# Decoder layer with 8 routed experts: the second product of each expert in fp32 matmuls instead of two fp16 halves

## The diff under test

The second weight of each expert is no longer staged and split. A DMA of 2 x 128 x 1024 fp32 for each expert (`load_second_weights`) puts it straight into the bytes that its two fp16 halves held. The 16 `split_high` and 16 `split_low` of these pieces are gone, and the orders of all engines are rewritten to match. `down` is one fp32 matmul for each of the 8 chunks, with the gelu's fp32 result as the stationary operand and 256 columns of W2 moving. `split_hidden` is gone; `weigh` has two operations instead of three. The order of `up` and `down` on TensorE stays.

```diff
 # TensorE
             def down(u, f, e):
-                at = W2_AT + f * 2 * D
-                o = bank[6 + u]
-                mm(o[:, 0:2 * D], ah[:, u, f, :], weights(e, at, 2 * D), start=(f == 0), stop=(f == FC - 1),
-                   skip_group_check=True)
-                last = mm(o[:, 0:D], al[:, u, f, :], weights(e, at, D), start=False, stop=(f == FC - 1),
-                          skip_group_check=True)
+                w2 = w_bytes[:, bass.ds(e + 2 * (W2_AT + f * 2 * D), 4 * D)].bitcast(F32)
+                last = mm(bank[6 + u][:, 0:D], act[:, u, f, :], w2, start=(f == 0), stop=(f == FC - 1))
...
-                        pe.wait_ge(v_al, n * 2 - 1)
+                        pe.wait_ge(a_g, n * 2 - 1)
...
+                if n == 1:
+                    pe.wait_ge(w2_ld, 16 * E)
 # DMA queue
+                elif u == "load_second_weights":
+                    if b == 5:
+                        for i in range(H // 2):
+                            sp.wait_ge(r_mv[i], B * 32)
+                    if b == 4:
+                        sp.wait_ge(pe_t[0], B * (H // 2))
+                    if b == 6:
+                        sp.wait_ge(pe_xc, B * 4)
+                        sp.wait_ge(pe_t[1], B * (H // 2))
+                    if b == 7:
+                        sp.wait_ge(pe_pv[0], B * 4)
+                        sp.wait_ge(pe_pv[1], B * 4)
+                    second = w_sb[:, bass.ds(b * EW2 + W2_AT, 4 * PIECE)].bitcast(F32).rearrange("p (j n) -> p j n", j=2)
+                    sp.dma_start(second, w_pieces[:, b * PIECES + DC:b * PIECES + 2 * DC, :]).then_inc(w2_ld, 16)
 # VectorE
-            def split_hidden(n, u, half):
-                dve.wait_ge(a_g, n * 2 + half + 1)
-                at = slice(4 * half, 4 * half + 4)
-                nc.vector.tensor_copy(ah[:, u, at, :], act[:, u, at, :]).then_inc(v_ah, 1)
-                dve.wait_ge(v_ah, n * 2 + half + 1)
-                nc.vector.tensor_tensor(al[:, u, at, :], act[:, u, at, :], ah[:, u, at, :], ALU.subtract).then_inc(v_al, 1)
...
-                nc.vector.scalar_tensor_tensor(yb[u], bank[6 + u][:, 0:D], 1.0 / W_SCALE,
-                                               b2_sb[:, bass.ds(e * D, D)], ALU.mult, ALU.add).then_inc(v_yt, 1)
-                dve.wait_ge(v_yt, n * 2 + 1)
-                nc.vector.scalar_tensor_tensor(yb[u], bank[6 + u][:, D:2 * D], 1.0 / W_SCALE, yb[u],
-                                               ALU.mult, ALU.add).then_inc(v_yt, 1)
-                dve.wait_ge(v_yt, n * 2 + 2)
+                nc.vector.tensor_tensor(yb[u], bank[6 + u][:, 0:D], b2_sb[:, bass.ds(e * D, D)], ALU.add).then_inc(v_yt, 1)
+                dve.wait_ge(v_yt, n + 1)
                 nc.vector.tensor_scalar(yb[u], yb[u], slot_w[:, bass.ds(n, 1)], None, ALU.mult).then_inc(v_y, 1)
```

More of the change, by code:

```diff
@@ L123 @@
 SCALAR_ORDER = """
[L124 to L143, removed]
+ph0.0 xt.0 ph1.0 sq.0 qc.0 wh0.0 xt.1 ph2.0 wh1.0 mk.0 ca0.0 ca1.0 ct0.0 ct1.0 sq.1 xt.2 qc.1 mc0.0 mc1.0 mc2.0 cx.0
@@ new lines @@
+ca2.0 mc3.0 mc4.0 ca3.0 mc5.0 mc6.0 mc7.0 xt.3 va.0 ca0.1 ca1.1 ct0.1 vc.0 sq.2 qc.2 wh0.1 ct1.1 se0.0 se1.0 se2.0
+ca2.1 ca3.1 se3.0 se4.0 wh1.1 sv0.0 se5.0 se6.0 se7.0 sv1.0 sv2.0 sv3.0 xt.4 ca0.2 ca1.2 ca2.2 sb.0 va.1 ca3.2 sq.3
+ct0.2 qc.3 se0.1 se1.1 ss.0 ct1.2 se2.1 se3.1 st0.0 st1.0 st2.0 se4.1 st3.0 se5.1 sv0.1 wh0.2 se6.1 se7.1 sv1.1 sv2.1
+sv3.1 ca0.3 ca1.3 cx.1 wh1.2 sb.1 va.2 xt.5 ce0.0 ce1.0 ce2.0 ce3.0 ct0.3 cv0.0 ce4.0 sq.4 ss.1 qc.4 ce5.0 ce6.0 cv1.0
+cv2.0 ce7.0 ca2.3 st0.1 st1.1 cv3.0 ca3.3 st2.1 st3.1 se0.2 se1.2 se2.2 vc.1 sv0.2 se3.2 cb.0 ct1.3 cx.2 sv1.2 se4.2
@@ new lines @@
+wh0.3 se5.2 se6.2 se7.2 ca0.4 sv2.2 ce0.1 sv3.2 ce1.1 ce2.1 ce3.1 ca1.4 sb.2 va.3 ce4.1 cv0.1 x2.0 ce5.1 ss.2 ct0.4
+sq.5 ce6.1 qc.5 ce7.1 cv1.1 st0.2 cv2.1 st1.2 wh1.3 xt.6 ca2.4 vc.2 cv3.1 se0.3 se1.3 se2.3 se3.3 ct1.4 st2.2 st3.2
+ca3.4 cb.1 se4.3 sv0.3 sv1.3 se5.3 se6.3 se7.3 sv2.3 ce0.2 cx.3 sv3.3 ce1.2 ce2.2 sb.3 x2.1 cv0.2 ca0.5 ca1.5 va.4
+ce3.2 sq.6 ce4.2 ce5.2 cv1.2 ce6.2 ce7.2 qc.6 ss.3 ct0.5 ct1.5 se0.4 se1.4 cv2.2 st0.3 st1.3 cv3.2 ca2.5 st2.3 xt.7
+sv0.4 se2.4 ca3.5 se3.4 se4.4 se5.4 st3.3 cb.2 sv1.4 sv2.4 ca0.6 ca1.6 vc.3 se6.4 se7.4 ce0.3 ce1.3 sv3.4 cv0.3 cx.4
@@ new lines @@
+ca2.6 ce2.3 sb.4 va.5 x2.2 sq.7 ce3.3 ce4.3 ct0.6 ce5.3 ss.4 qc.7 ce6.3 cv1.3 st0.4 st1.4 st2.4 ce7.3 ca3.6 cv2.3
+cv3.3 st3.4 se0.5 se1.5 se2.5 vc.4 se3.5 sv0.5 se4.5 cb.3 ct1.6 sv1.5 ca0.7 ca1.7 se5.5 se6.5 se7.5 sv2.5 ce0.4 sv3.5
+cx.5 ca2.7 ce1.4 ce2.4 sb.5 ce3.4 ca3.7 ce4.4 ce5.4 cv0.4 ce6.4 ss.5 x2.3 ce7.4 va.6 cv1.4 st0.5 st1.5 st2.5 cv2.4
+cv3.4 ct0.7 vc.5 ct1.7 se0.6 se1.6 se2.6 se3.6 sv0.6 st3.5 cb.4 wh0.4 wh1.4 sv1.6 se4.6 se5.6 se6.6 se7.6 sv2.6 ce0.5
+sv3.6 ce1.5 va.7 cx.6 sb.6 ce2.5 ce3.5 cv0.5 ce4.5 ce5.5 cv1.5 ce6.5 ss.6 ce7.5 cv2.5 x2.4 st0.6 st1.6 st2.6 vc.6
@@ L144 @@
+se0.7 cv3.5 se1.7 se2.7 st3.6 cb.5 se3.7 sv0.7 wh0.5 wh1.5 se4.7 se5.7 sv1.7 se6.7 se7.7 sv2.7 wh0.6 sv3.7 wh1.6 cx.7
+sb.7 ce0.6 ce1.6 ce2.6 gx.4 cv0.6 ce3.6 ce4.6 ce5.6 ss.7 cv1.6 ce6.6 ce7.6 st0.7 cv2.6 st1.7 cv3.6 x2.5 st2.7 st3.7
+vc.7 gw0.4 gw1.4 cb.6 gw2.4 ce0.7 ce1.7 ce2.7 ce3.7 cv0.7 ce4.7 ce5.7 ce6.7 ce7.7 cv1.7 gw3.4 cv2.7 cv3.7 wh0.7 cb.7
+x2.6 gw4.4 wh1.7 x2.7 fh.4
 """
 VECTOR_ORDER = """
-pl0.0 pl1.0 kv.0 la.0 wl0.0 ro0.0 ro1.0 ro2.0 kt.0 pl2.0 ro3.0 wl1.0 ct0.0 ct1.0 kv.1 wl2.0 la.1 kt.1 ro0.1 ro1.1
@@ L147 @@
[L147 to L161, removed]
@@ L162 @@
-wl2.6 cs.6 lg.5 wl3.6 gh3.4 ge.4 co.7 gS2.4 wl0.7 gh4.4 wl1.7 gS3.4 cw.7 gS4.4 cl.7 gR.4 cs.7 lg.6 wl2.7 wl3.7 lg.7
-fl.4
+pl0.0 pl1.0 kv.0 la.0 wl0.0 ro0.0 ro1.0 ro2.0 kt.0 pl2.0 ro3.0 wl1.0 ct0.0 ct1.0 kv.1 la.1 kt.1 ro0.1 ro1.1 ro2.1
+ro3.1 sm0.0 sm1.0 sm2.0 sm3.0 sm4.0 sm5.0 sm6.0 sm7.0 sn.0 kv.2 sc.0 ct0.1 la.2 wl0.1 ct1.1 ro0.2 ro1.2 sm0.1 ro2.2
+sm1.1 sm2.1 wl1.1 ro3.2 sm3.1 sm4.1 kt.2 so.0 sm5.1 sm6.1 sm7.1 sn.1 sw.0 sc.1 sl.0 kv.3 ct0.2 ss.0 la.3 ct1.2 ro0.3
+ro1.3 cm0.0 cm1.0 ro2.3 cm2.0 cm3.0 sm0.2 wl0.2 cm4.0 cm5.0 cm6.0 cm7.0 so.1 sm1.2 cn.0 sm2.2 cc.0 ro3.3 sm3.2 kt.3
@@ new lines @@
+sw.1 sl.1 sm4.2 ss.1 sm5.2 kv.4 sm6.2 la.4 wl1.2 ct0.3 sm7.2 sn.2 ro0.4 ro1.4 cm0.1 cm1.1 sc.2 co.0 ro2.4 cm2.1 cm3.1
+cm4.1 cm5.1 ct1.3 cm6.1 cw.0 cm7.1 ro3.4 cn.1 cl.0 cc.1 sm0.3 cs.0 sm1.3 so.2 kt.4 wl0.3 sm2.3 sw.2 sl.2 sm3.3 ss.2
+sm4.3 sm5.3 lg.0 sm6.3 ct0.4 kv.5 sm7.3 la.5 sn.3 sc.3 cm0.2 cm1.2 cm2.2 cm3.2 wl1.3 ro0.5 ro1.5 ro2.5 ct1.4 co.1
+cm4.2 sm0.4 cm5.2 cm6.2 cm7.2 cn.2 cw.1 cc.2 kt.5 sm1.4 cl.1 sm2.4 ro3.5 cs.1 so.3 sm3.4 sm4.4 sm5.4 sm6.4 sw.3 sm7.4
+sn.4 lg.1 sl.3 ss.3 kv.6 sc.4 la.6 ct0.5 ct1.5 ro0.6 cm0.3 cm1.3 cm2.3 cm3.3 ro1.6 ro2.6 sm0.5 co.2 cm4.3 cm5.3 cm6.3
@@ new lines @@
+cm7.3 cn.3 cc.3 ro3.6 cw.2 kt.6 cl.2 sm1.5 sm2.5 so.4 sm3.5 cs.2 sm4.5 sm5.5 kv.7 sw.4 sl.4 lg.2 ss.4 sm6.5 ct0.6
+sm7.5 la.7 sn.5 ro0.7 ro1.7 ro2.7 sc.5 cm0.4 cm1.4 co.3 cm2.4 cm3.4 ro3.7 cm4.4 cm5.4 cm6.4 cm7.4 ct1.6 cw.3 cn.4 cl.3
+cc.4 sm0.6 sm1.6 sm2.6 so.5 kt.7 cs.3 sw.5 sl.5 sm3.6 ss.5 sm4.6 sm5.6 sm6.6 sm7.6 sn.6 sc.6 lg.3 cm0.5 cm1.5 cm2.5
+ct0.7 ct1.7 cm3.5 co.4 cm4.5 cm5.5 cm6.5 cm7.5 wl0.4 cn.5 cw.4 cl.4 cc.5 sm0.7 sm1.7 sm2.7 so.6 sm3.7 wl1.4 sw.6 cs.4
+sl.6 sm4.7 ss.6 sm5.7 sm6.7 sm7.7 sn.7 sc.7 cm0.6 cm1.6 cm2.6 co.5 cm3.6 cm4.6 cm5.6 wl0.5 cw.5 cl.5 wl1.5 cs.5 cm6.6
@@ L164 @@
+cm7.6 cn.6 cc.6 wl0.6 so.7 wl1.6 sw.7 lg.4 sl.7 g1.4 ss.7 g2.4 g3.4 cm0.7 cm1.7 cm2.7 co.6 gh0.4 cm3.7 cm4.7 cm5.7
+gh1.4 gS0.4 cm6.7 cm7.7 gh2.4 cn.7 cc.7 cw.6 gS1.4 cl.6 cs.6 lg.5 gh3.4 ge.4 co.7 gS2.4 gh4.4 wl0.7 gS3.4 cw.7 gS4.4
+cl.7 gR.4 cs.7 lg.6 wl1.7 lg.7 fl.4
 """
@@ L175 @@
 SYNC_ORDER = """
[L176 to L184, removed]
+rl0.0 rl1.0 x.0 w0.0 rl2.0 w1.0 c.0 rl3.0 x.1 rl4.0 x.2 v.0 mv0.0 mv1.0 r.0 mv2.0 mv3.0 w0.1 mv4.0 mv5.0 mv6.0 mv7.0
+x.3 mc0.1 mc1.1 mv0.1 w1.1 mc2.1 mv1.1 v.1 x.4 mv2.1 mv3.1 mv4.1 mc3.1 mc4.1 mc5.1 mv5.1 mv6.1 mc6.1 mc7.1 mv7.1 mc0.2
+mc1.2 w0.2 mv0.2 mv1.2 mv2.2 mv3.2 mc2.2 mc3.2 mc4.2 r.1 c.1 x.5 mv4.2 w1.2 v.2 mv5.2 mc5.2 mc6.2 mv6.2 r.2 mv7.2
+mc7.2 w0.3 mv0.3 mv1.3 c.2 mc0.3 mc1.3 mc2.3 mc3.3 mv2.3 mv3.3 w1.3 mv4.3 mv5.3 mv6.3 mv7.3 mc4.3 mc5.3 mc6.3 x.6 s.0
+r.3 mc7.3 v.3 mc0.4 mv0.4 mc1.4 c.3 mv1.4 mv2.4 mv3.4 mc2.4 mc3.4 mc4.4 mc5.4 mv4.4 mv5.4 x.7 mv6.4 mv7.4 mc6.4 mc7.4
+w0.4 mc0.5 s.1 r.4 mv0.5 mv1.5 mc1.5 mc2.5 mv2.5 mv3.5 mv4.5 mc3.5 mc4.5 c.4 mv5.5 mc5.5 s.2 mc6.5 mc7.5 mv6.5 mv7.5
+mc0.6 mv0.6 mv1.6 mv2.6 mv3.6 mv4.6 mc1.6 mc2.6 c.5 mv5.6 mc3.6 mc4.6 mv6.6 mc5.6 r.5 mc6.6 mv7.6 mc7.6 mc0.7 w1.4
+mv0.7 mc1.7 mv1.7 s.3 mc2.7 mc3.7 c.6 mv2.7 mv3.7 r.6 mv4.7 mv5.7 mc4.7 mc5.7 mv6.7 mv7.7 mc6.7 mc7.7 r.7 w0.5 w1.5
+s.4 w0.6 w1.6 c.7 s.5 v.5 v.4 s.6 w0.7 w1.7 v.6 v.7 s.7
 """
@@ L197 @@
 LATE_T = NT - SEEN * TT
-LATE = [(5, 0), (5, 1), (5, 2), (5, 3), (6, 0), (6, 1), (4, 0), (4, 1), (4, 2), (4, 3), (7, 3), (6, 2), (6, 3), (7, 0), (7, 1), (7, 2)]
+LATE = [5, 6, 4, 7]
 def pairs_in_turn():
@@ L256, in piece_parts @@
         def piece_parts(e, j):
[L258 to L265, removed]
+            return [w_sb[:, bass.ds(e * EW2 + (a * DC * F + j * F), F)] for a in range(2)]
```

(104 more changed lines are left out.)

## The computation

```python
topk_probs, topk_idx = jax.lax.top_k(gate_probs, TOP_K)          # 2 of 8
...
h = jnp.einsum('bsd,edf->bsef', x, W1) + b1                      # 256 -> 1024
h = jax.nn.gelu(h, approximate=False)
y = jnp.einsum('bsef,efd->bsed', h, W2) + b2                     # 1024 -> 256
return jnp.einsum('bsed,bse->bsd', y, weights)
```

## The kernel as it stood

| | |
|---|---|
| time, median of 3 runs | 670.7 us (666.0 to 673.32) |
| span of the profiled execution | 664.9 us, first to last instruction |
| busy share of the span | PE 88%, PEld 65%, DVE 78%, ACT 61%, POOL 45% |
| `down`, high part times both halves of W2, line 1810 | 312 matmuls, 109.7 us busy, mean 379 ns |
| `down`, low part times high half, line 1812 | 312 matmuls, 85.1 us busy, mean 273 ns |
| chain that ended last | PE 62%, issue 13%, DVE 12%, POOL 6%, ACT 4% |

### Its profile

How to read it: one execution, slowest core, us unless ns; L and a number is a source line. 1 busy time by engine, 2 the same in 40 slices (tenths; PEclk the granted TensorE clock), 3 DMA queues, 4 the chain that set the end, 5 groups by cost and what they waited for, 6 DMA issues and landing times.

```text
span 664.9 us, 21311 instructions
## 1 busy us (share of the span) xinstructions
PE 586.4 (88%) x7553; PEld 432.8 (65%) x7553; DVE 515.6 (78%) x1101; ACT 408.3 (61%) x879; POOL 296.5 (45%) x247
## 2 busy tenths in 40 slices
PE   2669989999999999999997687789999999999990
PEld 1347656676766676666564455668888888888860
DVE  5887999997986887787787878688866766666665
ACT  4435767877678676777887686366544444444454
POOL 3889567542464655410212010335354444444434
PEclk9899999999999999999999799799999999999996
DMA  9445261352233222305354023322233333333535
GB/s 285 143 107 144 74 204 43 106 137 63 70 93 105 65 57 49 81 6 165 105 168 136 1 77 115 128 36 41 41 57 50 50 50 50 50 49 50 128 73 142
DMA packets 39921, 59.76 MB, mean 90 GB/s; under 512 B 6832, under 2 KB 27568, under 8 KB 39696
## 3 DMA queue, kind: packets, MB, share of 16 engines
q1 hardware_dynamic: 31952, 47.66, 24.0%
q0 software_dynamic: 7488, 10.23, 9.5%
q10 hardware_dynamic: 384, 0.52, 0.3%
HBM read 34.15 MB, written 11.67 MB: 69 GB/s over the span
## 4 chain that ended last, share of the span: by engine, by line
PE 62%; issue 13%; DVE 12%; POOL 6%; ACT 4%; DMA 2%; SPq 0%; ACTq 0%; DVEq 0%; POOLq 0%
PE bank L1810 10%; PE bank L1812 5%; PE bank L1400 4%; PE bank L1426 3%; PE scores L1800 3%; PE scores L1802 3%; PE scores L1457 3%; PE scores L1801 3%; DVE mxc L1174 3%; PE bank L1379 3%; PE bank L1800 2%; PE bank L1802 2%; PE bank L1801 2%; DVE mx L1139 2%; PE bank L1380 2%
## 5 line engine op out<-in xcount | busy, mean ns | idle before, releaser
L797 ACT ACTIVATE probs<-scores 128x768 f32<-128x768 f32 (+1 forms) x128 | 114.6, 917 | 47.4 <-PE scores L1433 30.6
L660 POOL DMA_INDIRECT acc_rows<-x,slot_row x39 | 64.3, 1649 | 106.7 <-DVE x L1306 95.7
L1810 PE MATMUL bank<-w_sb,wp 128*128 x312 | 109.7, 379 | 1.3 <-DVE wp L1293 1.3
L1174 DVE TENSOR_REDUCE mxc<-scores 128x4 f32<-128x1024 f32 x64 | 76.2, 1219 | 15.0 <-PE scores L1473 14.4
L1812 PE MATMUL bank<-w_sb,wp 128*128 x312 | 85.1, 273 | 0.0
L868 ACT ACTIVATE probs<-scores,b_sb 128x128 f32<-128x128 f32 x160 | 45.6, 368 | 55.9 <-PE scores L1802 55.9
L868 ACT ACTIVATE probs<-bank,b_sb 128x128 f32<-128x128 f32 x152 | 43.3, 368 | 51.5 <-PE bank L1802 51.5
L1291 DVE CAST wp<-probs 128x512 f16<-128x512 f32 x78 | 34.2, 439 | 49.3 <-ACT probs L868 49.2
L594 POOL TENSOR_TENSOR rstd<-rstd,minus_half 128x2 f32<-128x2 f32 x16 | 14.1, 879 | 121.8 <-DVE rstd L950 121.8
L1139 DVE TENSOR_REDUCE mx<-scores 128x6 f32<-128x768 f32 x64 | 59.6, 951 | 7.8 <-PE scores L1433 7.3
L1800 PE MATMUL scores<-xT,w_sb 128*128 128x128 f16 x320 | 60.2, 222 | 3.3 <-DVE xT L988 3.3
(11 more groups left out here) (288 smaller groups left out, 1699.0 us busy)
## 6 DMA issues: line engine op xcount, KB each, us to landing
w_sb<-w_sb SPq DMA_DIRECT2D x184, 64.0 KB, 2.2
wstage<-in_w_exp SPq DMA_DIRECT2D x16, 512.0 KB, 3.8
w_sb<-in_w_exp SPq DMA_DIRECT2D x8, 512.0 KB, 5.0
wp<-in_w_exp SPq DMA_DIRECT2D x8, 512.0 KB, 3.4
x_sb<-in_x_by_feature SPq DMA_DIRECT2D x8, 256.0 KB, 3.8
...
```

What stands on the lines that cost most here:

```text
L660: nc.gpsimd.indirect_dma_start(out=acc_rows[:, :], out_offset=bass.IndirectOffsetOnAxis(ap=slot_row[:, n:n + 1], axis=0), in_=yb[n % 2], i ...
L797: nc.scalar.activation(probs[:, 2 * (k % 4):2 * (k % 4) + 2, 0:cols], ps_p[pair[u, k, b]][:, :, 0:cols], ACT.Exp, scale=(SELF_SCALE, CROSS ...
L1174: nc.vector.tensor_reduce(mxc[:, 2 * k:2 * k + 2, :], ps_p[pair[u, k, b]][:, :, :].rearrange("p h (a k) -> p h a k", a=2), axis=AX.X, op=A ...
L1810: mm(o[:, 0:2 * D], ah[:, u, f, :], weights(e, at, 2 * D), start=(f == 0), stop=(f == FC - 1), skip_group_check=True)
```

## Forecast, written ahead of the run

The prediction took TensorE to bound the expert stage and summed 670.7 + 30 (fp32 matmul) + 12 (fp32 weight load) - 6.5 (splits and wait gone) = 706 us. Its range was 690 to 717 us.

## Measured

Change in run time: +5.1%.

The changed kernel takes 706.08 us (median of 4 runs, 702.79 to 707.67) against 671.42 us of the kernel before on the same chip: a ratio of 1.0507, with a 95% interval of 1.045 to 1.0564. That is 34.7 us more, with an interval of 30 to 38 us.

What follows compares the result with a forecast made beforehand.

Steps and rivals of the forecast that it cites:

- TensorE bounds the expert stage: Expert stage: TensorE busy all the time at full clock from 500 to 600 us, VectorE at 69%, ScalarE at 46%.
- The price of the fp32 matmul: `down` in the expert stage: about 0.43 us a matmul against 0.33 us, 0.10 us a step, 30 us over 8 x 39 steps.
- The load of fp32 weights: Expert stage: the `up` matmul ahead of `down` hides only half of the some 0.11 us load; 12 us counted.
- upper case: Expert stage: loading fp32 weights costs up to 0.06 us more a step, 18 us in all.
- What VectorE is spared in the expert stage: Expert stage: removing the hidden layer's split and one weighing operation from VectorE buys nothing.
- 5 us back at the start and between the stages: Ahead of the expert stage: some of the sixteen dropped splits stand in the chain where TensorE idles; 5 us saved.
- 1.5 us at the end: End of the kernel: the last tile no longer waits for its split, 1.5 us saved.
- 42 us for the matmul: Expert stage: the fp32 matmul's added time, 30 us for its price and 12 us for loading its weights.
- 6.5 us back: Outside the expert stage's steady work: 5 us saved at the start and between stages, 1.5 us at the end.

## Looking back

### Why the prediction was right

The kernel became slower because the second product of each expert costs TensorE 6.53 - 5.51 = 1.02 us more in each of 39 tiles, in a stage where TensorE is busy 100 of 100 us at the full clock. With the fp32 matmul put alone into the kernel before, on the bytes of the two fp16 halves, it took 707.43 us against 670.37 us, 37.1 us more; the change with two fp16 matmuls of the old shapes put back in its place, on other operands, took 664.69 us, 5.7 us less than before. The time forecast, 706 us, was met, but three of its terms were not right: the load of the fp32 weights was sized twice too large, the work taken from VectorE in the expert stage was put at nothing, and 5 us were expected back ahead of that stage. Their errors cancel in part.

- TensorE bounds the expert stage: right. Its busy share there is 100% before and after, while VectorE fell from 69% to 18% without the time following.
- The price of the fp32 matmul, 30 us, read off another fp32 product of the same kernel: right. In a row of them each record of 256 columns is 0.216 us behind the one before it, and a matmul has two, so it costs 0.43 us, where the two fp16 matmuls of before cost 0.33 us. A fp16 matmul of 256 columns takes 0.11 us there, so 256 columns in fp32 cost what 1024 in fp16 would. The Trainium skill, "FP8 and Floating Point Precision", section "TensorE Precision Notes", counts four passes for true FP32; the cost in this trace agrees (0.43 us against 0.11 us), though it shows as two records. Of the 1.02 us a tile, 0.17 us are the load below; the remaining 0.85 us compare with a forecast of 8 x 0.10 = 0.80 us. For 39 tiles that forecast makes 31 us, which its sum has as 30.
- The load of fp32 weights, 12 us: the mechanism was right, the size twice too large. A matmul of `down` (the second product) directly behind one of `up` (the hidden layer) starts its second half 0.057 us late, by three orders of the same matmuls: 6.41 us a tile with one such `down`, 6.53 us with three, 6.75 us with seven. The two loads of an fp32 matmul start 0.11 us apart in the trace, and the matmul of `up` ahead covers 0.055 us of that. The loads of fp32 weights last 190 ns in the trace and those of fp16 weights 98 ns. The forecast let all eight steps of a tile pay in its upper case and took two thirds of that. Only three pay: `down` runs four steps behind `up`, so half of the chunks follow each other in a row, where the fp32 matmul ahead hides the load, and one follows the transposes. That is 3 x 0.057 = 0.17 us a tile and about 6 us in all. The Trainium skill, "TensorE: Matmul & The Clock Gate", section "Weight-path perf modes — Fast Weight Load (FWL) and DoubleRow", says that the fast weight load is on where the number of weights is 128 and their type is not FP32; the two durations, 190 and 98 ns, agree.
- What VectorE is spared in the expert stage buys nothing: wrong. Before, TensorE stalled in the third tile behind VectorE, which had gate work and the split of the hidden layer to do; the tile took 8.59 us. With the whole change but two fp16 matmuls in place of the fp32 one it took 5.56 us, and the expert stage was 3.0 us shorter.
- 5 us back at the start and between the stages, 1.5 us at the end: the end is right (1.2 us less behind the last transposes, and the wait of 1.3 us for the last split is gone). The 5 us were not found. The whole gain of the rest of the change is 5.7 us (3 to 11), 3.0 of it in the expert stage and 1.2 behind it by the traces, and the 1.5 us left are less than the interval. With the fp32 matmul in both kernels the rest of the change is worth no more than about 1 us (707.43 against 706.08 us). So the sixteen splits that left attention bought nothing that can be told from the scatter; TensorE is busy 96.4 of 100 us in the middle of attention with them and 96.8 without them.

Put together from the traces: with the rest of the change in both, the fp32 matmul lengthens the expert stage by 35.3 us (212.1 to 247.4) and what follows it by 2.1 us (28.6 to 30.7), together 37.4 us, some 31 of them the price of the matmul and 6 the load. The rest of the change takes back 3.0 + 1.2 = 4.2 us. That leaves 33.2 us, against 34.7 us of the medians (30 to 38). The forecast had 42 us for the matmul and 6.5 us back, 35.5 us in all: too much by 4.6 us on the one side and by 2.3 us on the other. That the forecast lies within 0.1 us of the median is luck: the runs of the changed kernel alone spread over 4.9 us.
